# Four column tiles in the first mode layer, and four row buffers with leads of two rows in the second

**Profiler page.** How to read it: one execution, slowest core, us unless ns; L and a number is a source line. 1 busy time by engine, 2 the same in 40 slices (tenths; PEclk the granted TensorE clock), 3 DMA queues, 4 the chain that set the end, 5 groups by cost and what they waited for, 6 DMA issues and landing times. The chain is left out here.

```text
span 5156.6 us, 126913 instructions
## 1 busy us (share of the span) xinstructions
PE 4759.1 (92%) x40360; PEld 3637.5 (71%) x40360; DVE 3465.3 (67%) x6123; ACT 2778.9 (54%) x4892; POOL 2717.2 (53%) x2842
## 2 busy tenths in 40 slices
PE   2799999897776699999999999999789999999999
PEld 2799999797776588888888888888544444444444
DVE  7355455345665477777777777777677777777777
ACT  1122122233554366666666666666467777777777
POOL 4000000115771488888888888888344444444444
PEclk9999899898998899999999999999899999999999
DMA  0567465674551455555555555555655555555555
GB/s 4 161 184 207 130 202 172 254 270 142 193 193 60 146 166 175 176 167 174 177 166 173 177 167 172 178 166 171 209 177 199 206 194 203 196 202 204 196 200 191
DMA packets 740807, 915.26 MB, mean 177 GB/s; under 512 B 45047, under 2 KB 686712, under 8 KB 703608
## 3 DMA queue, kind: packets, MB, share of 16 engines
q1 hardware_dynamic: 740732, 914.33, 53.6%
HBM read 636.05 MB, written 278.13 MB: 177 GB/s over the span
## 5 line engine op out<-in xcount | busy, mean ns | idle before, releaser
L1725 POOL TENSOR_TENSOR qz<-q,inv_den 128x512 f32<-128x512 f32 x512 | 651.2, 1272 | 698.0 <-ACT inv_den L1712 698.0
L1266 PE MATMUL mid_ps<-toeplitz,u 128*128 128x256 f16 x6144 | 758.3, 273 | 0.5 <-issue 0.5
L1278 PE MATMUL y_ps<-toeplitz,mid 128*128 128x256 f16 x6144 | 754.4, 273 | 0.6 <-DVE mid L1359 0.6
L1199 POOL TENSOR_TENSOR v_norm<-v,channel_scalars 128x512 f32<-128x512 f32 x512 | 533.1, 1041 | 395.3 <-DVE v L1352 395.2
L1266 PEld LDWEIGHTS mid_ps<-toeplitz,u 128*128 128x128 f16 x6144 | 580.8, 98 | 115.7 <-issue 51.3
L1278 PEld LDWEIGHTS y_ps<-toeplitz,mid 128*128 128x128 f16 x6144 | 601.1, 98 | 70.4 <-DVE mid L1359 0.8
L1352 DVE SCALAR_TENSOR_TENSOR v<-field_ps,channel_scalars,xin 128x512 f32<-128x512 f32 x512 | 384.4, 751 | 343.0 <-PE field_ps L1252 338.4
L1214 POOL TENSOR_TENSOR u<-v_norm,u 128x512 f16<-128x512 f32 x512 | 593.1, 1158 | 40.0
L1322 ACT ACTIVATE conv_junk<-xout 128x512 f32<-128x512 f32 x512 | 323.5, 632 | 502.4 <-DVE xout L1370 502.4
L1738 DVE TENSOR_SCALAR q_relu<-q_ps,layer_biases 128x512 f32<-128x512 f32 x512 | 384.4, 751 | 306.6 <-ACT q_exp L1702 306.2
L1680 PE MATMUL den_ps<-q,w_den 128*128 128x512 f32 x1024 | 529.5, 599 | 10.2 <-DVE q L1748 10.0
(11 more groups left out here) (252 smaller groups left out, 8762.7 us busy)
## 6 DMA issues: line engine op xcount, KB each, us to landing
quad<-in_x SPq DMA_DIRECT2D x512, 256.0 KB, 3.8
xin<-in_x SPq DMA_DIRECT2D x512, 256.0 KB, 3.7
x<-xout SPq DMA_DIRECT2D x512, 256.0 KB, 3.4
att_in<-x SPq DMA_DIRECT2D x128, 1024.0 KB, 6.8
out<-att_out SPq DMA_DIRECT2D x128, 1024.0 KB, 4.8
w_row<-in_w SPq DMA_DIRECT2D x32, 2048.0 KB, 7.8
toeplitz<-kernel_parts SPq DMA_DIRECT2D x128, 384.0 KB, 4.0
sample_rows<-x SPq DMA_DIRECT2D x32, 1024.0 KB, 5.4
```

The costliest lines, as they stand in the source:

```text
L1199: return nc.gpsimd.tensor_tensor(out[:].rearrange("p t w -> p (t w)"), v[k % 4][:].rearrange("p t w -> p (t w)"), by, ALU.mult)
L1266: last = nc.tensor.matmul(ps_m[k % 2][:, m, :], u[k % 2][:, f, t, P * m:P * (m + 1)], matrix_rows(j, 0, g, t), start=t == 0 and (f, g) == ...
L1278: last = nc.tensor.matmul(ps_y[k % 2][:, m, :], mid[k % 2][:, f, t, P * m:P * (m + 1)], matrix_rows(j, 1, g, t), start=t == 0 and (f, g) = ...
L1725: nc.gpsimd.tensor_tensor(qz[k % 4][:], q[k % 4][:], inv_den[k % 2][:], ALU.mult).then_inc(scaled, 1)
```

**Starting point.**

| what | before |
|---|---|
| median of 3 runs | 5156.17 us (5137.98 to 5182.29) |
| the profiled execution's own time | 5158.4 us |
| its span in the profile | 5156.6 us |
| mean granted TensorE clock | 0.974 |
| TensorE matmul (PE) busy | 4759.1 us, 92% |
| VectorE (DVE) busy | 3465.3 us, 67% |
| ScalarE (ACT) busy | 2778.9 us, 54% |
| GpSimd (POOL) busy | 2717.2 us, 53% |
| DMA | 915.26 MB, mean 177 GB/s |

**Task.**

```python
# layer 0: K0 x K0 = 32 x 32 modes, real weights, then a 128 x 128 matrix
blk = einsum('bimn,hiomn->bhomn', rfftn(gn(x))[:, :, :32, :32], weight)
x = x + einsum('bchw,oc->bohw', irfftn(padded(blk)), fc_w) + fc_b
# layer 1: KX x KY = 64 x 33 modes, complex weights, 4 heads of 32 channels
x_freq = rfft2(gn(x)).reshape(B, 4, 32, fH, fW)
active = einsum('bhiXY,hioXY->bhoXY', x_freq[..., :64, :33], weight_real + 1j * weight_imag)
x = x + irfft2(padded(active)) + bias
# layer 2: a long convolution along both axes; layer 3: linear attention with 8 heads
```

**Change tried.** In the first mode layer the four matmuls of a group g no longer add up in the same 32 PSUM partitions (which they could because their packed operands held zeros at each other's columns); each writes partitions 32m to 32m+31, with `start` and `stop` of its own. The blocks are picked up by 16 copies of 64 elements a partition in place of 8 of 128. In the second, the weights, `turned` and `added` have four buffers in place of two, `twice` has one in place of two, and ScalarE's head copies and VectorE's transposes run two rows ahead of the copies back and the sums.

```diff
@@ layer0_products
-        turned = [sb(f"turned0_{j}", [Q, G, P // Q, PACK, B, 2]) for j in range(ROWS)]
+        turned = [sb(f"turned0_{j}", [P, G, P // Q, PACK, B, 2]) for j in range(ROWS)]
-        ps = [[ctx.enter_context(nc.psum_tensor(f"mix0_ps{j}{t}", [Q, G // 2, P], F32)) for t in range(2)]
+        ps = [[ctx.enter_context(nc.psum_tensor(f"mix0_ps{j}{t}", [P, G // 2, P], F32)) for t in range(2)]
...
                 for g in range(G):
-                    out = ps[buf][g // (G // 2)][:, g % (G // 2), :]
                     for m in range(PACK):
-                        last = nc.tensor.matmul(out, packed[buf][:, m, g, :], w0[j][:, m, g, :], start=m == 0,
-                                                stop=m == PACK - 1)
+                        out = ps[buf][g // (G // 2)][Q * m:Q * (m + 1), g % (G // 2), :]
+                        last = nc.tensor.matmul(out, packed[buf][:, m, g, :], w0[j][:, m, g, :], start=True, stop=True)
...
                         s = slice(Q * q, Q * (q + 1))
-                        for r in range(2):
-                            out = low[s, :, bass.ds(k, 1), r, :].rearrange("p b o (m g) -> p b (o m) g", g=G)
-                            last = nc.scalar.copy(out, turned[j][:, :, q, :, :, r].rearrange("p g m b -> p b m g"))
+                        for m in range(PACK):
+                            out = low[s, :, bass.ds(k, 1), :, G * m:G * (m + 1)].rearrange("p b o r g -> p b (o r) g")
+                            own = turned[j][Q * m:Q * (m + 1), :, q, m]
+                            last = nc.scalar.copy(out, own.rearrange("p g b r -> p b r g"))
@@ layer1_products
-        ROWS, HEADS, HC = 2, 4, C // 4
+        ROWS, TAILS, HEADS, HC = 2, 4, 4, C // 4
-        w = [[sb(f"w1_row{j}{r}", [P, KY, HC]) for r in "ri"] for j in range(ROWS)]
+        w = [[sb(f"w1_row{j}{r}", [P, KY, HC]) for r in "ri"] for j in range(TAILS)]
-        turned = [sb(f"turned{j}", [HC, KY, 2, HEADS, B]) for j in range(ROWS)]
-        added = [sb(f"added{j}", [P, B, 2, KY]) for j in range(ROWS)]
-        twice = [sb(f"twice{j}", [P, B, RI]) for j in range(ROWS)]
+        turned = [sb(f"turned{j}", [HC, KY, 2, HEADS, B]) for j in range(TAILS)]
+        added = [sb(f"added{j}", [P, B, 2, KY]) for j in range(TAILS)]
+        twice = sb("twice", [P, B, RI])
...
# SyncE: weights into TAILS buffers
-                    sp.wait_ge(mixed, reusable(i * ROWS + j, ROWS))
+                    sp.wait_ge(mixed, reusable(i * TAILS + j, TAILS))
...
# TensorE: PSUM and scaled keep ROWS buffers
-                        out = ps[j][n // PER_PART][:, n % PER_PART, :]
-                        by_ri = scaled[j][:, n].rearrange("p t h b -> p (t h b)")
+                        out = ps[j % ROWS][n // PER_PART][:, n % PER_PART, :]
+                        by_ri = scaled[j % ROWS][:, n].rearrange("p t h b -> p (t h b)")
...
# ScalarE
-            with sc.Fori(0, KX // ROWS) as i:
-                for j in range(ROWS):
-                    k = i * ROWS + j
-                    sc.wait_ge(back, done(k))
...
-                    sc.wait_ge(steps, k * STEPS + STEPS)
-                    nc.scalar.copy(row_of(k), added[j][:].rearrange("p b r y -> p b (r y)")).then_inc(copied, 1)
+            side_by_side(sc, TURNS, TAILS, [(2, heads), (0, copy_back)])
...
# VectorE
-            turn_back(0, 0)
-            with ve.Fori(0, KX // ROWS - 1) as i:
-                for j in range(ROWS):
-                    turn_back(i * ROWS + j + 1, (j + 1) % ROWS)
-                    sums(i * ROWS + j, j)
-            turn_back(KX - 1, 1)
-            sums(KX - 2, 0)
-            sums(KX - 1, 1)
+            side_by_side(ve, TURNS, TAILS, [(2, turn_back), (0, sums)])
```

More of the change, by code:

```diff
@@ L670, in sb @@
             return ctx.enter_context(nc.sbuf_tensor(name, shape, F32))
-        ROWS, HEADS, HC = 2, 4, C // 4
+        ROWS, TAILS, HEADS, HC = 2, 4, 4, C // 4
         PARTS, PER_PART = 3, KY // 3
-        w = [[sb(f"w1_row{j}{r}", [P, KY, HC]) for r in "ri"] for j in range(ROWS)]
+        w = [[sb(f"w1_row{j}{r}", [P, KY, HC]) for r in "ri"] for j in range(TAILS)]
         scaled = [sb(f"scaled{j}", [P, KY, 3, HEADS, B]) for j in range(ROWS)]
-        turned = [sb(f"turned{j}", [HC, KY, 2, HEADS, B]) for j in range(ROWS)]
-        added = [sb(f"added{j}", [P, B, 2, KY]) for j in range(ROWS)]
-        twice = [sb(f"twice{j}", [P, B, RI]) for j in range(ROWS)]
+        turned = [sb(f"turned{j}", [HC, KY, 2, HEADS, B]) for j in range(TAILS)]
+        added = [sb(f"added{j}", [P, B, 2, KY]) for j in range(TAILS)]
+        twice = sb("twice", [P, B, RI])
         ps = [[ctx.enter_context(nc.psum_tensor(f"mix1_ps{j}{t}", [HC, PER_PART, HC], F32)) for t in range(PARTS)]
               for j in range(ROWS)]
-        loaded = [[sem(f"w1_loaded{j}{r}") for r in "ri"] for j in range(ROWS)]
+        loaded = [[sem(f"w1_loaded{j}{r}") for r in "ri"] for j in range(TAILS)]
         zeroed, staged, mixed, steps, back, headed, copied = (
@@ L687, in layer1_products @@
         STEPS = 4
+        TURNS = KX // TAILS
         def row_of(k):
@@ L696, in _ @@
         def _(sp):
-            with sp.Fori(0, KX // ROWS) as i:
-                for j in range(ROWS):
-                    sp.wait_ge(mixed, reusable(i * ROWS + j, ROWS))
+            with sp.Fori(0, TURNS) as i:
+                for j in range(TAILS):
+                    sp.wait_ge(mixed, reusable(i * TAILS + j, TAILS))
                     for r in range(2):
-                        src = a["w1_im" if r else "w1_re"][bass.ds(i * ROWS + j, 1)].rearrange("x c y o -> c (x y) o")
+                        src = a["w1_im" if r else "w1_re"][bass.ds(i * TAILS + j, 1)].rearrange("x c y o -> c (x y) o")
                         sp.dma_start(w[j][r][:], src).then_inc(loaded[j][r], 16)
@@ L729, in _ @@
             start(pe, mixed)
-            with pe.Fori(0, KX // ROWS) as i:
-                for j in range(ROWS):
+            with pe.Fori(0, TURNS) as i:
+                for j in range(TAILS):
+                    k = i * TAILS + j
                     for r in range(2):
                         pe.wait_ge(loaded[j][r], i * 16 + 16)
-                    pe.wait_ge(staged, done(i * ROWS + j))
-                    pe.wait_ge(back, reusable(i * ROWS + j, ROWS))
+                    pe.wait_ge(staged, done(k))
+                    pe.wait_ge(back, reusable(k, ROWS))
                     for n in range(KY):
-                        out = ps[j][n // PER_PART][:, n % PER_PART, :]
-                        by_ri = scaled[j][:, n].rearrange("p t h b -> p (t h b)")
+                        out = ps[j % ROWS][n // PER_PART][:, n % PER_PART, :]
+                        by_ri = scaled[j % ROWS][:, n].rearrange("p t h b -> p (t h b)")
                         nc.tensor.matmul(out, by_ri[:, 16:48], w[j][0][:, n, :], start=True, stop=False)
@@ L746, in _, with heads, copy_back @@
             start(sc, headed, copied)
-            with sc.Fori(0, KX // ROWS) as i:
-                for j in range(ROWS):
-                    k = i * ROWS + j
-                    sc.wait_ge(back, done(k))
[L752 to L756, removed]
-                    sc.wait_ge(steps, k * STEPS + STEPS)
-                    nc.scalar.copy(row_of(k), added[j][:].rearrange("p b r y -> p b (r y)")).then_inc(copied, 1)
+            def heads(i, j):
+                k = i * TAILS + j
+                sc.wait_ge(back, done(k))
+                sc.wait_ge(copied, reusable(k, TAILS))
+                for h in range(HEADS):
+                    last = nc.scalar.copy(added[j][head(h)].rearrange("p b r y -> p r b y"),
+                                          turned[j][:, :, :, h, :].rearrange("p y r b -> p r b y"))
+                last.then_inc(headed, 1)
+            def copy_back(i, j):
+                k = i * TAILS + j
+                sc.wait_ge(steps, k * STEPS + STEPS)
+                nc.scalar.copy(row_of(k), added[j][:].rearrange("p b r y -> p b (r y)")).then_inc(copied, 1)
+            side_by_side(sc, TURNS, TAILS, [(2, heads), (0, copy_back)])
         @block.vector
@@ L764, in _, with turn_back, sums @@
             start(ve, back)
-            def turn_back(k, j):
+            def turn_back(i, j):
+                k = i * TAILS + j
                 ve.wait_ge(mixed, done(k))
-                ve.wait_ge(headed, reusable(k, ROWS))
+                ve.wait_ge(headed, reusable(k, TAILS))
                 for t in range(PARTS):
                     out = turned[j][:, PER_PART * t:PER_PART * (t + 1)].rearrange("p y r h b -> p (y r h b)")
-                    last = nc.vector.transpose(out, ps[j][t][:].rearrange("p y o -> p (y o)"))
+                    last = nc.vector.transpose(out, ps[j % ROWS][t][:].rearrange("p y o -> p (y o)"))
                 last.then_inc(back, 1)
-            def sums(k, j):
+            def sums(i, j):
+                k = i * TAILS + j
                 def link(ins, n):
@@ L783, in sums @@
                 link(tt(flat, flat, mask, ALU.mult), 1)
```

(15 more changed lines are left out.)

**Outcome.** The edit saved 2.7% of the run time.

| what | before | after |
|---|---|---|
| median of the runs | 5157.76 us (4 runs, 5137.98 to 5182.29) | 5014.2 us (4 runs, 5011.69 to 5035.54) |
| the profiled execution's own time | 5158.4 us | 5011.69 us |
| its span in the profile | 5156.6 us | 5009.9 us |
| mean granted TensorE clock | 0.974 | 0.972 |
| PE, DVE, ACT, POOL busy | 4759.1, 3465.3, 2778.9, 2717.2 us | 4596.1, 3458.7, 2839.4, 2727.3 us |

The ratio of after to before is 0.9729, with a 95% interval of 0.9679 to 0.9778: 143.6 us less by the medians.

What follows compares the result with a forecast made beforehand. The prediction took TensorE to bound the first mode layer and a ScalarE-VectorE ring the second; gains of 65 and 48 us, together 113, gave 5043 us, range 5000 to 5110.

Steps and rivals of the forecast that it cites:

- TensorE's row falls to some 2 us in the first layer: First mode layer: if matmuls in different column tiles overlap, TensorE needs some 2 us a row, where a row took 7.65.
- Next comes the weights' transfer, 5.6 us a row, with ScalarE's 4 us below it: First mode layer: the next limit is moving 2.1 MB a row at 374 GB/s, 5.6 us; ScalarE's 16 copies take about 4.
- First layer: 65 us less: First mode layer: 2.05 us saved in each of 32 rows, 65 us in all.
- The ring of the second layer opens, and GpSimd sets 4.85 us a row: Second mode layer: leads of two rows end the alternation of ScalarE and VectorE; GpSimd, somewhat slowed, sets 4.85 us, not 5.6.
- The term 0.75 us x 64 = 48: Second mode layer: 0.75 us saved in each of 64 rows, 48 us in all.
- Everything behind stays: Behind the two mode layers: the rest of the kernel takes the same time as before.
- The strongest way to the other side, neighbours one after the other at 273 ns: First mode layer: matmuls in different column tiles don't overlap, 17.5 us a row, about 5420 us; no separate chance, slower overall 0.05.
- The milder one: First mode layer: column tiles merely keep the old pace, only the second layer gains, 5108 us; no separate chance given.

**Why the prediction was right.**

The prediction was 5043 us (5000 to 5110), faster; measured were 5014.2 us, and of the 143.6 us between the medians the change accounts for about 124, where 113 were forecast.

The main cause: in the first mode layer TensorE was the limit, with narrow matmuls one after the other in the same 32 columns, one instruction each 109 ns. In four different column tiles four of them run at once, and the 64 instructions of a row take 1.95 us at full clock, not 7. The layer fell from 263.1 to 196.9 us. With the two loops around these matmuls exchanged, so that neighbours share a tile, and all else as changed, a row's 64 instructions took 5.95 us and the layer 232.3 us.

The second cause: in the second mode layer ScalarE and VectorE waited for each other in every row, a ring: VectorE's sums for ScalarE's head copies, and ScalarE's copy back for the sums. With the head copies run ahead of the copy back the layer fell from 387.8 to 331.9 us; that exchange alone, with the old buffers, brought 339.6.

Point by point:

- **TensorE's row falls to some 2 us in the first layer.** Right: 1.95 us at full clock, 3.0 us at half. One of its supports wasn't: the second layer's instructions, 0.033 us each, were called equally narrow, but each moves 32 columns of weights where the first layer's move 128, and all of them go to one column tile, so they say nothing of tiles that overlap. That they give the same 2 us is luck.
- **Next comes the weights' transfer, 5.6 us a row, with ScalarE's 4 us below it.** The number was right (5.7 us) and the reason wrong. Two terms were mis-sized against each other. The transfer was taken from the layer's first loads, 374 GB/s; with half of ScalarE's copies left out it ran at 431 GB/s, 4.9 us a row. The half-sized copies were put at 0.25 us each, two thirds of the old ones' 0.375; they take 0.31, 5.0 us a row, and every second row ScalarE waits 1.1 to 1.6 us more for the transposes. The forecast left this wait out: the transposes stand behind VectorE's sums, and those wait for TensorE's projection of the row that ScalarE has just copied. With half of the weights' bytes left out the layer took 193.7 us, within 1 us of a kernel with the same code and all of the weights (194.4 to 196.9 in three); with half of the copies left out it took 169.8. So ScalarE's copies and this wait bound it, while the DMA engines were busy 0.94 of the time.
- **First layer: 65 us less.** 66.2 us in the profiled pair, partly by luck, as the row's 5.7 us came from another limit than the forecast's.
- **The ring of the second layer opens, and GpSimd sets 4.85 us a row.** Right, and a little better: 4.78 us a row, GpSimd busy 37.94 of 40 us. That GpSimd is the limit is read from this and from TensorE's waits for it; no run took work from it. It was slowed a little, as forecast: its longer operation from 662 to 731 ns, while the shorter one fell from 486 to 466, with VectorE busy 28.6 of 40 us in place of 25.2. The term 0.75 us x 64 = 48 held for the rows: from the first mixing instruction's start to the last one's the layer took 359.1 us (1212.0 to 1571.1) and then 310.3 (1122.7 to 1433.0), 48.8 less. It left out the layer's end: from there to the last sum 13.8 us became 6.7, which makes 55.9 in all, 8 of the 11 us by which the forecast gain fell short.
- **Everything behind stays.** Right: 3571.7 and 3570.2 us from the second layer's last sum to the end.
- **The rest, some 20 us of the medians' difference.** It isn't the change's. The profiled execution of before spent 50 us of the spectrum stage at half the TensorE clock, and that of after did not; other kernels with the change met one or two of them. From the first weights' issue to the end the two differ by 123.6 us. The lowest runs point the same way: 5 of 21 runs of before took 5127 to 5138 us, typically 5131, and the lowest of after 5012, 119 us less. That before meets such a stretch more often than after is not shown; after has only four runs.
- **The strongest way to the other side, neighbours one after the other at 273 ns,** didn't come true, and even in the same tile they follow at 109 ns. The milder one, that the tiles keep the old pace and only the second layer gains, didn't either: the first layer's change alone took 64.6 us off the median.

**What to carry to other kernels.**

Matmuls that use 32 of 128 columns should alternate between column tiles from one instruction to the next; grouping them by tile threw 35 of the layer's 66 us away. When the limit of a stage is taken away, size the next two limits from what each engine will do (a ScalarE copy of half the elements still took 72% of the time, and an engine also waits for its place in a chain) and not from its busy share: a DMA share of 0.94 bound nothing here. Where two engines hand a row to and fro, moving one step of one engine a row ahead can bring most of what more buffers and deeper leads bring (48 of 56 us).

**What the runs showed of the hardware that was not expected.**

- In the spectrum stage, whose code no kernel here changes, TensorE's granted clock fell to 0.50 while the engine was busy, and 236 instructions ran in 50 us where 442 ran at 1.00. In the profiled execution of before TensorE was busy 19.13 of the 20 us ahead of the fall, at 1.00, and 50.00 of 50 us in the stretch. The clock records of four of the traces have such a stretch standing alone, each time 54.6 us long, beginning at 504.8, 596.8, 770.8 and 771.6 us; what brings it on isn't shown. Of 21 runs of before 5 took 5127 to 5138 us, 14 took 5154 to 5162 and 2 took 5176 to 5183, and where the record has the run's mean granted clock it is 0.978 to 0.979, 0.972 to 0.974 and 0.967: steps of about 24 us, which fit one such stretch more or less, 23 us in the profiled pair.
- With 16 instructions in a row to each column tile, those around the change of the tile overlap (starts 30 ns apart in place of 109).
- A copy of 32 x 64 elements on ScalarE took 299 ns, one of 32 x 128 took 417: half of the elements took 72% of the time.
- The weights' transfer ran at 374 GB/s with a DMA share of 0.94, and at 431 with 1.01, so the share is no measure of the rate that is left. TensorE ran at a mean granted clock of 0.79 to 0.83 in the first layer of after, where it was busy 24 to 26 of 40 us, against 1.00 in that of before, where it was full.
- With a busier VectorE the longer of GpSimd's two operations in the second layer slowed by 10%, and the shorter one got 4% faster, so a pair took 4% more. The Trainium skill's page "SBUF — State Buffer", section "Who interferes with whom", says that a VectorE instruction with two SBUF inputs contends with a GpSimd instruction that reads SBUF. The longer operation's 662 and 731 ns fit that, the shorter one's 486 and 466 don't show it, and no run here took VectorE's part away to tell.
